# A four-layer convolution and attention kernel: the weights' partition sums as a matmul with ones, the group loop written out, and the mixing matmul two steps later

## What was changed

The sum over partitions of a weight tile's column `wsum` becomes a matmul of a 128x128 tile of ones with that column, into a PSUM bank that VectorE reads; the bias that was added to the "v3" tile's column by GpSimd is a second, accumulating matmul. GpSimd's step does nothing now. The loop over the 13 passes is a Python loop, so its code is written out 13 times, and TensorE's waits at the head of each pass, with the reset of its bank bookkeeping, are gone. The mixing matmul and what depends on it come two steps later after VectorE's variance (`MIX_AFTER = 5` for 3), and the orders of steps are new, one per engine, though the ones shown are the same on all engines. The other engines' calls change in the same way and are left out.

```diff
+        ones_sq = tokens_ab[:, P:2 * P]
...
-        CONV_STEPS = 37
+        MIX_AFTER = 5
+        CONV_STEPS = 31 + 2 * MIX_AFTER
...
-        EARLY_WEIGHTS = 5
-        EARLY = list(
-            'CCCCCCWCCCCCCWCCCCCCWCCCCCCWCCCCCWCCCCCCCC')
-        FIRST = list(
-            'ACAWWCCAWWCCAWCACWCAWCCCAWCCAACWCACCWCCCACACWWACWAWWACWCCAWC'
-            'ACWACCACACCACCCADCDADDDDADDADDADDDADDDDADDAADDAADAADADDADDAD'
-            'DADDDDDADDDAAA')
-        WITH_CONV = list(
-            'BBBABBBABBAABABABBABABABABABABBABBABABBABABABABABABABABABABB'
-            'BBACABCACBCACBCAAACCBCCACBABCCBCBCBBABCCCACBCCACBCACBCCABCCB'
-            'CBCBACBCCBCBCABCACB')
-        BOTH = [x for x in WITH_CONV if x != "C"]
-        STEPS_A = BOTH.count("A")
+        EARLY = (
+            'CCCCCCWCCCCCCCCWCCCCCCWCCCCCCCCWCCCCCWCCCCCCCC')
+        FIRST = {
+            'pe': (
+                'ACAWWCCAWWCCAWCACCCWCAWCCCAWCCAACWCACCWCCCACACWAWCAWWAWCCCWC'
+                'CAWCACWACCACACCACCACDADCDDADDDDDDADDADDADDDDDDADDADDDDDDADAD'
+                'AAAADDADDADDADDDDADAAA'),
...
+        LOOP = {
+            'pe': (
+                'BBBABBBABBAABABABBABABABABABABBABBABABBABABABABABABABABABABB'
+                'BBACABCACBCACBCAAACCCCBCCACBABCCBCBCBBABCCCCBCCCABCCCCBACCCA'
+                'CBACBBCBACCBCCBCBCABCAB'),
...
+        BOTH = {e: x.replace('C', '') for e, x in LOOP.items()}
+        STEPS_A = BOTH['pe'].count('A')
...
-            run(FIRST, A=stage_a(0, True), W=w, C=conv(1, early[1]), D=conv(2, early[0]))
+            run(FIRST[name], A=stage_a(0, True), W=w, C=conv(1, early[1]), D=conv(2, early[0]))
             begin("loop", 0)
-            with eng.Fori(0, NG - 3) as i:
-                begin("both", i)
-                run(WITH_CONV, A=stage_a(i + 1, True), B=stage_b(i), C=conv((i, 3), steady))
+            for i in range(NG - 3):
+                begin(f"both{i}", i)
+                run(LOOP[name], A=stage_a(i + 1, True), B=stage_b(i), C=conv(i + 3, steady))
             begin("late", NG - 3)
-            run(BOTH, A=stage_a(NG - 2, True), B=stage_b(NG - 3))
+            run(BOTH[name], A=stage_a(NG - 2, True), B=stage_b(NG - 3))
             begin("tail", NG - 2)
-            run(BOTH, A=stage_a(NG - 1, False), B=stage_b(NG - 2))
+            run(BOTH[name], A=stage_a(NG - 1, False), B=stage_b(NG - 2))
             begin("end", NG - 1)
...
                 def weights():
-                    yield from steps(WEIGHT_STEPS)
+                    for u in range(WEIGHT_STEPS):
+                        j = tile_at(u - 1)
+                        if j is not None:
+                            b = take(j, ("wsum", j), w_read, 1)
+                            pe.wait_ge(w_sum, j + 1)
+                            if tiles[j][0] == "v3":
+
+                                pe.wait_ge(const_ok, 1)
+                                mm(banks[:, b, 0:1], ones_sq, bias_sq, start=True, stop=False)
+                            mm(banks[:, b, 0:1], ones_sq, wsum[:, j:j + 1], start=tiles[j][0] != "v3",
+                               stop=True).then_inc(w_all, 1)
+                        yield
 
                 def conv(i, place):
                     yield from steps(2)
                     for l in range(2):
-                        yield from steps(7 + l)
+                        yield from steps(MIX_AFTER + 4 + l)
 
...
                 def begin(lead, b):
                     turn.update(lead=lead, seen={})
-                    if lead in ("rows", "first"):
-                        if lead == "first":
-                            pe.wait_ge(w_lo, splits(3))
-                        return
+                    if lead == "first":
+                        pe.wait_ge(w_lo, splits(3))
                     if lead == "loop":
                         pe.wait_ge(w_lo, splits(len(tiles)))
-                        return
-                    turn.update(last={}, open=set(), next=0)
-
-                    if lead != "early":
-                        pe.wait_ge(xl_ok[2].sem, xl_ok[2].n(b, KC))
-                        pe.wait_ge(res_ok[3].sem, res_ok[3].n(b, 0))
-                    if lead in ("both", "late", "tail"):
-                        pe.wait_ge(xl_ok[0].sem, xl_ok[0].n(b, 2 * KC))
-                    if lead in ("both", "late"):
-                        pe.wait_ge(mix_read.sem, mix_read.n((b, 2), 2))
 
                 pe.wait_ge(pad_ok, 1)
-                turns(pe, weights, conv, rows_in, stage_a, stage_b, begin)
+                turns("pe", pe, weights, conv, rows_in, stage_a, stage_b, begin)
...
                 def weights():
                     for u in range(WEIGHT_STEPS):
-                        j = tile_at(u)
-                        if j is not None:
-
-                            pool.wait_ge(w_sum, j + 1)
-                            if tiles[j][0] == "v3":
-
-                                pool.wait_ge(const_ok, 1)
-                                pool.tensor_tensor(wsum[:, j:j + 1], wsum[:, j:j + 1], bias_sq,
-                                                   ALU.add).then_inc(w_bias, 1)
-                                pool.wait_ge(w_bias, 1)
-                            pool.partition_all_reduce(wall[:, j:j + 1], wsum[:, j:j + 1], P, RED.add).then_inc(w_all, 1)
                         yield
 
...
-                        yield from steps(11)
+                        yield from steps(MIX_AFTER + 8)
...
+                pool.memset(ones_sq, 1.0).then_inc(pool_const, 1)
...
-                        yield from steps(9)
+                        yield from steps(MIX_AFTER + 6)
...
                 def tile_scale(j):
-                    total = wall[:, j:j + 1]
+                    total, summed = wall[:, j:j + 1], bank("wsum", j)[:, 0:1]
                     dve.wait_ge(w_all, j + 1)
                     n, o = tiles[j]
                     if n == "tern":
 
-                        link(v.tensor_scalar(tsc[:, 0:1], total, 1.0 / (C * C), 1e-6, ALU.mult, ALU.max))
+                        v.tensor_scalar(tsc[:, 0:1], summed, 1.0 / (C * C), 1e-6, ALU.mult,
+                                        ALU.max).then_inc(w_read.sem, 1)
+                        dve.wait_ge(w_read.sem, w_read.n(j, 1))
                         link(v.reciprocal(tsc[:, 1:2], tsc[:, 0:1]))
                         st = staged(j)
                         v.tensor_scalar(tsc[:, 2:3], tsc[:, 0:1], 1.0 / 127.0, None, ALU.mult)
@@ -1397,7 +1420,8 @@
                         return
 
                     power, scale = wsc[tiles[j]][:, 0:1], wsc[tiles[j]][:, 1:2]
-                    link(v.tensor_scalar(total, total, 2.0 ** -100, None, ALU.max))
+                    v.tensor_scalar(total, summed, 2.0 ** -100, None, ALU.max).then_inc(w_read.sem, 1)
+                    dve.wait_ge(w_read.sem, w_read.n(j, 1))
...
-                        yield from steps(3)
+                        yield from steps(MIX_AFTER)
```

More of the change, by code:

```diff
@@ L19 @@
 AX = mybir.AxisListType
-RED = bass.bass_isa.ReduceOp
 P = 128
@@ L298, in build @@
         w_all = sem("w_all")
-        w_bias = sem("w_bias")
+        w_read = sig("w_read")
         w_scale = sem("w_scale")
@@ L381, in build @@
-        BOTH = [x for x in WITH_CONV if x != "C"]
-        STEPS_A = BOTH.count("A")
+        EARLY = (
[5 more added lines that the diff above has]
+                'AAAADDADDADDADDDDADAAA'),
+            'act': (
+                'ACAWWCCAWWCCAWCACCCWCAWCCCAWCCAACWCACCWCCCACACWAWCAWWAWCCCWC'
+                'CAWCACWACCACACCACCACDADCDDADDDDDDADDADDADDDDDDADDADDDDDDADAD'
+                'AAAADDADDADDADDDDADAAA'),
+            'dve': (
+                'ACAWWCCAWWCCAWCACCCWCAWCCCAWCCAACWCACCWCCCACACWAWCAWWAWCCCWC'
+                'CAWCACWACCACACCACCACDADCDDADDDDDDADDADDADDDDDDADDADDDDDDADAD'
+                'AAAADDADDADDADDDDADAAA'),
+            'pool': (
+                'ACAWWCCAWWCCAWCACCCWCAWCCCAWCCAACWCACCWCCCACACWAWCAWWAWCCCWC'
+                'CAWCACWACCACACCACCACDADCDDADDDDDDADDADDADDDDDDADDADDDDDDADAD'
+                'AAAADDADDADDADDDDADAAA'),
+            'sp': (
+                'ACAWWCCAWWCCAWCACCCWCAWCCCAWCCAACWCACCWCCCACACWAWCAWWAWCCCWC'
+                'CAWCACWACCACACCACCACDADCDDADDDDDDADDADDADDDDDDADDADDDDDDADAD'
+                'AAAADDADDADDADDDDADAAA'),
+        }
@@ L403, in hand_over, with turns @@
             yield from rows_in(i + 1 if ahead else None, i)
-        def turns(eng, weights, conv, rows_in, stage_a, stage_b, begin):
+        def turns(name, eng, weights, conv, rows_in, stage_a, stage_b, begin):
             begin("early", 0)
@@ L764, in _ @@
                     next(w if which == "W" else c)
-                run(FIRST, A=stage_a(0, True), W=w, C=conv(1, early[1]), D=conv(2, early[0]))
-                with sp.Fori(0, NG - 3) as i:
+                run(FIRST["sp"], A=stage_a(0, True), W=w, C=conv(1, early[1]), D=conv(2, early[0]))
+                for i in range(NG - 3):
                     sp.wait_ge(bk_ok[2].sem, bk_ok[2].n(i + 1, GS))
```

(24 more changed lines are left out.)

## The computation

```python
def _L0_conv_ref(x, f1_w, f1_b, f2_w, f2_b, v_w, v_b):        # L1 is the same, with other weights
    x5 = x.reshape(B, H, ch, 6, 6)                             # H = 32 heads of 16 channels
    patches = x5.reshape(B, H, ch, 3, 2, 3, 2)
    means, maxs = patches.mean(axis=(2, 4, 6)), patches.max(axis=(2, 4, 6))
    def squeeze_excite(f):                                     # the "mixing" over heads
        h = jax.nn.relu(jnp.einsum('bhij,h->bij', f, f1_w) + f1_b[0])
        return h[:, None] * f2_w[None, :, None, None] + f2_b[None, :, None, None]
    fusion = squeeze_excite(means) * v_w[0] + squeeze_excite(maxs) * v_w[1] + v_b[0]
    gate = jax.nn.sigmoid(_upsample_3_to_6(fusion))
    return x5 * gate[:, :, None] + x5
...
# L2: attention over the 36 positions of a sample (16 heads of 32, masked), then a linear layer
#     whose weights are w_quant = clip(round(weight / mean(abs(weight))), -1, 1)
# L3: attention with 32 query heads and 8 key heads of 16, then W1 (512 to 2048), a rounded gelu, W2 (2048 to 512)
```

## Where the time went without the edit

| what | before |
|---|---|
| time, median of three runs | 2726.73 us |
| the profiled execution: its time | 2723.5 us |
| its span | 2721.7 us |
| PE busy | 2281.9 us (84%) |
| DVE (VectorE) busy | 1819.7 us (67%) |
| ACT (ScalarE) busy | 1442.9 us (53%) |
| POOL (GpSimd) busy | 681.9 us (25%) |
| instructions in the profile | 54505 |
| DMA | 58.31 MB, mean 21 GB/s |

### Its profile

How to read it: one execution, slowest core, us unless ns; L and a number is a source line. 1 busy time by engine, 2 the same in 40 slices (tenths; PEclk the granted TensorE clock), 3 DMA queues, 4 the chain that set the end, 5 groups by cost and what they waited for, 6 DMA issues and landing times.

```text
span 2721.7 us, 54505 instructions
## 1 busy us (share of the span) xinstructions
PE 2281.9 (84%) x19968; PEld 1746.7 (64%) x19968; DVE 1819.7 (67%) x4599; ACT 1442.9 (53%) x3347; POOL 681.9 (25%) x948
## 2 busy tenths in 40 slices
PE   0414889989889989989998998999898998999887
PEld 0213667766767767666766776676776767676756
DVE  4537586767767676777758676776767677765744
ACT  3523564545646564555556464554656455555634
POOL 0111232222222132223223132222313222322312
PEclk9657889999999989999998999999999999999989
DMA  3310000000000000000000000000000000000000
GB/s 128 109 46 18 10 19 20 19 20 10 10 19 19 20 19 20 19 20 4 16 20 19 20 19 20 10 10 20 19 20 19 20 19 19 3 8 10 1 10 10
DMA packets 83203, 58.31 MB, mean 21 GB/s; under 512 B 67888, under 2 KB 67888, under 8 KB 80944
## 3 DMA queue, kind: packets, MB, share of 16 engines
q1 hardware_dynamic: 82864, 54.02, 7.2%
HBM read 35.14 MB, written 18.87 MB: 20 GB/s over the span
## 4 chain that ended last, share of the span: by engine, by line
PE 54%; issue 19%; DVE 15%; POOL 6%; ACT 4%; DMA 1%; POOLq 0%; DVEq 0%; SPq 0%; ACTq 0%
PE banks L465 37%; PE banks L514 3%; PE banks L560 3%; POOL region_b L862 3%; POOL work_a L800 2%; PE banks L545 2%; PE banks L535 2%; PE banks L508 2%; PE banks L485 1%; PE banks L613 1%; PE banks L476 1%; DVE row_max_b L1239 1%; DVE region_b L1250 1%; PE banks L529 1%; DVE region_b L1207 1%
## 5 line engine op out<-in xcount | busy, mean ns | idle before, releaser
L465 PE MATMUL banks<-region_b,hi_w 128*128 128x288 f16 x2048 | 382.7, 287 | 0.0
L862 POOL TENSOR_TENSOR region_b<-qT_b,region_b 128x288 f16<-128x288 f32 x256 | 226.8, 890 | 536.5 <-ACT region_b L1089 536.5
L465 PE MATMUL banks<-xT_hi_b,hi_w 128*128 128x288 f16 x1024 | 308.7, 301 | 1.4 <-DVE xT_lo_b L1195 1.0
L465 PE MATMUL banks<-xT_lo_b,hi_w 128*128 128x288 f16 x1024 | 307.9, 301 | 0.0
L465 PE MATMUL banks<-xT_hi_b,lo_w 128*128 128x288 f16 x1024 | 307.0, 300 | 0.0
L465 PE MATMUL banks<-region_b,lo_w 128*128 128x288 f16 x1024 | 293.7, 287 | 0.0
L1239 DVE TENSOR_REDUCE row_max_b<-banks 72x16 f32<-72x576 f32 x128 | 95.7, 747 | 244.4 <-PE banks L514 243.2
L465 PEld LDWEIGHTS banks<-region_b,hi_w 128*128 128x128 f16 x2048 | 201.0, 99 | 48.5
L1070 ACT ACTIVATE h_steps<-banks,descale 128x288 int16<-128x288 f32 x256 | 127.5, 498 | 142.4 <-PE banks L465 142.3
L800 POOL TENSOR_TENSOR region_b<-region_b,block 128x288 f32<-128x288 f32 x128 | 85.1, 670 | 397.4 <-ACT region_b L1048 377.4
L800 POOL TENSOR_TENSOR work_a<-kvT_a,block 128x576 f32<-128x576 f32 x128 | 155.4, 1219 | 74.7 <-ACT kvT_a L1021 33.0
(11 more groups left out here) (291 smaller groups left out, 6573.7 us busy)
## 6 DMA issues: line engine op xcount, KB each, us to landing
kvT_a<-conv_out SPq DMA_DIRECT2D x64, 144.0 KB, 3.5
out_tokens<-region_b SPq DMA_DIRECT2D x16, 576.0 KB, 5.0
after_attention_a<-in_x SPq DMA_DIRECT2D x13, 576.0 KB, 3.8
conv_out<-after_attention_a SPq DMA_DIRECT2D x13, 576.0 KB, 3.2
region_b<-in_w SPq DMA_DIRECT2D x6, 1024.0 KB, 4.8
region_b<-in_q SPq DMA_DIRECT2D x2, 1024.0 KB, 6.2
lo_w<-in_o SPq DMA_DIRECT2D x2, 1024.0 KB, 10.3
lo_w<-in_w SPq DMA_DIRECT2D x2, 1024.0 KB, 4.9
```

Of the source, the lines that this page charges most:

```text
L465: r = mm(dst, wp[:, c, cols], xp[:, c, :], start=(c == 0 and k == 0), stop=(c == chunks - 1 and k == 2))
L862: pool.tensor_tensor(al[:, g, :], hs[:, g % FB, :], ah[:, g, :], ALU.subtract).then_inc(al_ok.sem, 1)
```

## Timing with the edit

The edit saved 3.1% of the run time.

| what | before | after |
|---|---|---|
| time, median of four | 2725.07 us (2722.89 to 2731.53) | 2640.14 us (2639.71 to 2640.68) |
| ratio, with its 95% interval | | 0.9691 (0.9679 to 0.9704) |
| the profiled execution's span | 2721.7 us | 2638.6 us |
| PE busy | 2281.9 us (84%) | 2288.9 us (87%) |
| first store of a result is issued at | 438.4 us | 389.3 us |

The change is 3.1% faster. The last three rows split the gain of 83.1 us in the span: 49.2 us ahead of the first store, 27.0 us in the 12 distances between stores (2.25 us each), and 6.9 us behind them.

The account below looks back on a forecast made before the run. The prediction took TensorE to bound the steady loop, with pauses at fixed places in each of 13 passes. From 2727 us it took 85 us for the loop and 45 us for the prologue: 2597 us, between 2550 and 2650 us.

Parts of the forecast that it names:

- The prologue, 45 us forecast: Weights' sums before the loop: a ones matmul under 1 us replaces each GpSimd reduction, gaining 45 of some 60 us.
- The mixing wait of 5.8 us a pass and the half clock behind it: TensorE before a mixing matmul in each pass: issuing it two steps later removes up to 5.8 + 2.2 us a pass.
- The border of two passes, 1.9 us a pass forecast: Gap taken for the loop body's end: written-out code removes it, 24.3 us in all, 1.9 a pass.
- The share of the loop's gain that would come back, a third of 9.9 us a pass: Loop: VectorE is busy, so part of the wait returns at later lines; two thirds of 129 us counted, 85 us.
- The way to the other side: Prologue and loop: TensorE stalls for VectorE's sums, late code costs some 12 us a pass; about 2750 us, slower 0.03.

## Review

### Why the prediction was right in its direction and too large in its gain

The change takes the kernel from 2725.07 to 2640.14 us, ratio 0.9691 (0.9679 to 0.9704). The main cause is two gains of about the same size, less a loss: with the matmul sums alone the kernel took 2664.07 us, with the loop written out alone 2664.39 us (2728.52 us for the kernel before beside them), with both in the old order of steps 2611.42 us, and the new order, meant as part of the change, took 29 us back. The prediction said 2597 us, range 2550 to 2650; the time lies inside the range, but one of the three steps behind it failed and another was mis-sized.

- **The prologue, 45 us forecast: held.** With the sums alone, the first result is stored 49.2 us earlier, as with the whole change. A tile's sum now is some 0.6 us on TensorE, where GpSimd's reduction showed 0.4 us of work and GpSimd stood still for 5.8 to 7.8 us between a reduction and an ordinary instruction, on either side of it. The new sums make TensorE wait for ScalarE's squares, up to 12.1 us at a time, but only in the first 153 us, of which it was busy for 30 us before the change.
- **The mixing wait of 5.8 us a pass and the half clock behind it: this step failed.** A small matmul that mixes the heads waits for features from VectorE and GpSimd. The prediction said that issuing it two steps later "leaves TensorE dense work to do". The wait is 5.7 us after the change, and the clock falls to 0.50 behind it as before. A step is a place in a written order; the two added ones stand next to the others of the convolution, with no dense step between them, so the matmul has the same 32 steps of stage A and 41 of stage B ahead of it on TensorE. (The prediction called it the second mixing matmul of a pass; the one that waits 5.8 us is the first layer's, the first of the two.) With four dense steps really put in front of it, the wait was gone. And the new order moves the second layer's matmul three dense steps earlier, where it waits 1.04 us. With the old order put back, the pass took 151.32 us, with the new one 153.58 us: a loss of 2.26 us a pass, 27 us over the 12 distances, and 4.2 us ahead of the first store.
- **The border of two passes, 1.9 us a pass forecast: mis-sized.** Where one pass of the hardware loop ends and the next begins, TensorE stood still. Only its waits that had no releaser in the profile were counted, 24.3 us in 13, and taken for one gap a pass. They stand at two places, five at the border and six behind the next 17 matmuls (one is in the prologue, one behind the loop). Another 21.9 us stood on the line of waits for VectorE's last residual tile, most of it the same border gap in other passes. Over 12 passes the gap ahead of the first matmul was 33.0 us, the second one 7.2 us, and the lower clock behind them (0.62 in the next 3.1 us at one border) cost 12.5 us. Writing the loop out, with TensorE's waits at the head of each pass gone, made the pass 4.5 us shorter. With these waits put back, 2.26 us of that were lost again; the hardware loop itself was the rest, 1.47 us a pass where both kernels sum on TensorE and 2.25 us against the kernel before.
- **The share of the loop's gain that would come back, a third of 9.9 us a pass.** The prediction expected TensorE to wait for VectorE a little later instead. For the kernel as changed the question did not arise, since the wait never went. When TensorE's mixing matmul was put behind four more dense steps, the kernel took 2613.28 us and the pass was 2.05 us shorter: of 5.7 us idle and about 2.2 us of half clock, 3.7 us came back as a wait for VectorE's rounded tile and up to 1.2 us as one for its high part. So keeping two thirds was too much even for a change that does move the matmul; this one kept about a quarter.
- **Two errors met.** The loop was to give 85 us and gave 27.0 us between the stores and 6.9 us behind: 4.5 us a pass for the border instead of 1.9, nothing for the wait instead of most of 8.0, and 2.3 us lost to the order. That the time stayed in the range is luck: it is owed to the border, which gave more than counted.
- **The way to the other side** was that the code of 13 written-out passes arrives late and that TensorE's attention work stalls for the sums. It did not appear: the written-out pass is faster by 4.5 us, the profile has fewer packets of instructions (159 and 79 for 184 and 155), and with the sums on TensorE the first store comes earlier.

What stays open: why the hardware loop lengthens the gap at the border and has a second one in the kernel before, and why this second gap went when only the prologue's sums were changed (the mean pass fell by 0.8 us). Also open: the new order and the waits put back are unlike edits with unlike waits, and both give passes of 153.6 us, one after the other, where the old order without the waits has 152.1, 150.9 and 150.9 us in turn. So a pass is not just the sum of its waits, and the 2.26 us that each costs should not be carried to another kernel as the price of either.

### What to carry to other kernels

Before a matmul is called "later", count what stands ahead of it on its own engine: added steps that follow one another leave it where it was, and a new order has to be timed apart from the change that it comes with (here 2611.42 us without it, 2640.14 us with it). Group the waits by place and not by releaser, since one gap at a loop's border showed under two names and one name stood for two places, and add the stretch at the lower clock behind it. A sum over partitions of one column was far cheaper on TensorE, which had gaps here; whether GpSimd's reductions would have done as well with several of them put one behind the other was not tried.

### What the runs showed of the hardware that was not expected

- A reduction over partitions on GpSimd of a 128x1 column has 0.4 us of busy time. Each change between such a reduction and an ordinary GpSimd instruction, in either direction, cost 5.8 to 7.8 us that the profile shows as "issue" and not as busy; three reductions in a row took 1.14 us together. A matmul with ones does the same sum in 0.56 us. The Trainium skill lists such reductions among what only GpSimd can do (GPSIMD Engine Reference, "When to use GPSIMD"); here the measurement decides, as the sum over partitions ran on TensorE.
- The clock fell behind an idle gap of 2.98 us (0.62 in the next 3.14 us) and did not behind one of 1.94 us (1.00 in the next 3.21 us). With the sums alone it fell behind one gap of 2.98 us (0.70) and not behind another of the same length (1.00), and with the mixing matmul two dense steps later it was 0.66 in the 5 us behind the same wait of 2.77 us in some passes and 1.00 in others.
- Writing 13 passes out cost no visible fetch time: the pass went from 155.83 to 151.32 us, with no idle time at its border.
